# The low-weight product of an embedding projection split in two: a constant shift ahead of u, and 64 rows of upair

**Trace summary.** One profiled execution on the slowest core, in us unless ns is written; L12 is line 12 of the kernel. 1 busy time (PEld: TensorE's weight loads), 2 busy tenths in 40 slices (PEclk: granted clock), 3 DMA queues, 4 the chain that ended last, 5 costly groups with the idle time before them and its releaser, 6 DMA issues.

```text
span 612.1 us, 15659 instructions
## 1 busy us (share of the span) xinstructions
PE 503.5 (82%) x6247; PEld 388.7 (64%) x6247; DVE 509.1 (83%) x979; ACT 369.3 (60%) x833; POOL 412.9 (67%) x425
## 2 busy tenths in 40 slices
PE   2777676887798878999888889999789799996688
PEld 1555454765575656776666667767577677764465
DVE  6699999879879898788999998899989988986331
ACT  0357765677555666677657566776566666773132
POOL 6777777777777777777777777777777777710100
PEclk9979977778789999999989999999979799998679
DMA  7211212313433211513132212322232115120200
GB/s 243 61 26 29 63 28 64 112 32 93 72 86 75 63 28 28 126 39 83 29 81 65 65 27 70 60 70 43 66 79 64 25 28 104 29 67 39 55 1 0
DMA packets 60799, 37.01 MB, mean 60 GB/s; under 512 B 49636, under 2 KB 50612, under 8 KB 60472
## 3 DMA queue, kind: packets, MB, share of 16 engines
q1 hardware_dynamic: 45528, 21.54, 12.8%
q0 software_dynamic: 13472, 13.74, 11.8%
q10 hardware_dynamic: 1728, 0.74, 0.5%
HBM read 27.05 MB, written 8.93 MB: 59 GB/s over the span
## 4 chain that ended last, share of the span: by engine, by line
PE 61%; DVE 16%; issue 10%; ACT 9%; POOL 2%; DMA 1%; ACTq 1%; DVEq 0%
PE ps_b L548 21%; PE ps_u L482 9%; PE ps_y L493 8%; PE ps_z L504 5%; PE ps_t L467 5%; PE ps_y L494 4%; PE ps_t L459 4%; DVE var_y L943 3%; POOL emb L405 2%; DVE upair L916 2%; DVE tvec L952 2%; ACT ysq L670 2%; ACT ushift L664 2%; ACT upair L663 2%; PE ps_b L606 1%
## 5 line engine op out<-in xcount | busy, mean ns | idle before, releaser
L405 POOL DMA_INDIRECT emb<-in_table,ids x416 | 409.8, 985 | 129.2 <-issue 126.2
L493 PE MATMUL ps_y<-upair,wg_hi 128*128 128x512 f32 x128 | 64.8, 506 | 57.0 <-issue 42.9
L670 ACT ACTIVATE ysq<-ps_y 128x512 f32<-128x512 f32 x128 | 75.3, 589 | 60.2 <-PE ps_y L494 60.0
L916 DVE TENSOR_TENSOR upair<-ps_u,upair 64x512 fp32r<-64x512 f32 x128 | 88.2, 689 | 14.6 <-ACT ushift L664 10.2
L943 DVE TENSOR_REDUCE var_y<-ysq 128x16 f32<-128x512 f32 x128 | 86.3, 682 | 14.4 <-ACT ysq L670 11.8
L482 PE MATMUL ps_u<-mix,scaled 128*128 128x192 f32 (+4 forms) x512 | 93.0, 331 | 0.0
L482 PEld LDWEIGHTS ps_u<-mix,scaled 128*128 128x128 f32 x512 | 88.4, 216 | 0.0
L952 DVE TENSOR_TENSOR tvec<-ps_y,rstd_y 128x512 f32<-128x512 f32 x128 | 82.5, 687 | 2.2
L663 ACT ACTIVATE upair<-ps_u 64x512 fp32r<-64x512 f32 x128 | 75.7, 591 | 12.9 <-PE ps_u L482 11.2
L493 PEld LDWEIGHTS ps_y<-upair,wg_hi 128*128 128x128 f32 x128 | 25.0, 195 | 84.2 <-issue 66.2
L664 ACT ACTIVATE ushift<-ps_u 64x512 fp32r<-64x512 f32 x128 | 74.5, 582 | 0.0
(11 more groups left out here) (146 smaller groups left out, 785.6 us busy)
## 6 DMA issues: line engine op xcount, KB each, us to landing
pairs<-gram_now SPq DMA_DIRECT2D x16, 544.0 KB
emb<-in_table,ids POOLq DMA_INDIRECT x416, 2.5
dense<-in_dense SPq DMA_DIRECT2D x8, 512.0 KB
feat<-pairs SPq DMA_DIRECT2D x76, 32.0 KB
feat<-pairs SPq DMA_DIRECT2D x140, 16.0 KB
feat<-in_Wl SPq DMA_DIRECT2D x1, 1280.0 KB, 9.0
feat<-in_W SPq DMA_DIRECT2D x1, 1280.0 KB, 5.9
zn<-in_W SPq DMA_DIRECT2D x1, 512.0 KB, 9.9
```

Of the source, the lines that this page charges most:

```text
L405: nc.gpsimd.indirect_dma_start(emb[it % 2][:, i, g, :], None, a["table"], bass.IndirectOffsetOnAxis(ap=ids[:, it, g, i:i + 1], axis=0),).t ...
L493: pe.matmul(ps_y[g][:, :], wg_hi[:], upair[:, g, :], start=True, stop=False)
L670: nc.scalar.activation(ysq[:, g, :], ps_y[g][:, :], ACT.Square).then_inc(a_sq, 1)
L916: V.tensor_tensor(upair[DS:P, g, :], ps_u[DS * g:DS * g + DS, :], upair[0:DS, g, :].bitcast(F32), ALU.subtract).then_inc(d_lo_u, 1)
```

**Old kernel.**

| | before |
|---|---|
| median of 3 runs | 615.7 us (612.87 to 617.13) |
| profiled execution, its own time | 613.92 us |
| its span in the profile | 612.1 us |
| TensorE busy, matmuls | 503.5 us (82%) |
| TensorE busy, weight loads | 388.7 us (64%) |
| VectorE busy | 509.1 us (83%) |
| ScalarE busy | 369.3 us (60%) |
| GpSimd busy | 412.9 us (67%) |
| granted TensorE clock, mean | 0.93 |

**Computes.**

```python
x = layer_norm(dense_t @ Wd.T, gd, bd)
y = layer_norm(jnp.einsum('bnd,ed->bne', sparse_t, Ws), gs, bs)   # 64 -> 128, normalised over e
y = jnp.einsum('bne,pn->bep', y, Wsi)                            # 26 features -> 32
y = layer_norm(y, gsi, bsi)                                      # normalised over the 32
T = jnp.concatenate([x[:, None, :], jnp.swapaxes(y, 1, 2)], axis=1)
Z = jnp.einsum('bnd,bmd->bnm', T, T)
out = layer_norm(Z[:, TRIL_I, TRIL_J] @ Wl.T, gl, bl)[:, :384]
h = jnp.concatenate([out, r_dense_t], axis=1)
h = jnp.maximum(h @ W_top1 + b_top1, 0.0)
h = jnp.maximum(h @ W_top2 + b_top2, 0.0)
y = h @ W_top3
```

**Patch.** The projection has three products in place of two. The first multiplies wg_lo with ushift, which now has no group index, holds zeros in rows 0 to 63 and the constant shift rows below; it waits only for ps_y[g] to be free. The second multiplies the 64 low-weight rows of wg_lo with the high part of u in upair and waits for ScalarE. The third, wg_hi with upair, waits for VectorE's low part. ScalarE makes one copy of u instead of two. In the preparation one of two copies into ushift goes and a fill with zeros comes in.

```diff
--- before.py
+++ after.py
@@ -221,7 +221,7 @@
         prod = sb("prod", [P, 8, DS])
         var_s, std_s, rstd_s = sb("var_s", [P, 8]), sb("std_s", [P, 8]), sb("rstd_s", [P, 8])
         upair = sb("upair", [P, 2, 512], F32R)
-        ushift = sb("ushift", [P, 2, 512], F32R)
+        ushift = sb("ushift", [P, 512], F32R)
         ysq = sb("ysq", [P, 2, 512])
         var_y, std_y, rstd_y = sb("var_y", [P, 2, BS]), sb("std_y", [P, 2, BS]), sb("rstd_y", [P, 2, BS])
         tvec = sb("tvec", [P, 2, 2, 4, TW])
@@ -486,12 +486,13 @@
                 mm.then_inc(s_u, 1)
 
             def project(k, g):
-                pe.wait_ge(a_hi, 2 * k + g + 1)
-                pe.wait_ge(d_lo_u, 2 * k + g + 1)
                 if k:
                     pe.wait_ge(d_t, 2 * k + g - 1)
-                pe.matmul(ps_y[g][:, :], wg_hi[:], upair[:, g, :], start=True, stop=False)
-                pe.matmul(ps_y[g][:, :], wg_lo[:], ushift[:, g, :], start=False, stop=True).then_inc(s_y, 1)
+                pe.matmul(ps_y[g][:, :], wg_lo[:], ushift[:], start=True, stop=False)
+                pe.wait_ge(a_hi, 2 * k + g + 1)
+                pe.matmul(ps_y[g][:, :], wg_lo[0:DS, :], upair[0:DS, g, :], start=False, stop=False)
+                pe.wait_ge(d_lo_u, 2 * k + g + 1)
+                pe.matmul(ps_y[g][:, :], wg_hi[:], upair[:, g, :], start=False, stop=True).then_inc(s_y, 1)
 
             def gram_y(k, g):
                 pe.wait_ge(d_x, k + 1)
@@ -660,8 +661,7 @@
 
             def u_high(k, g):
                 act.wait_ge(s_u, k + 1)
-                nc.scalar.activation(upair[0:DS, g, :], ps_u[DS * g:DS * g + DS, :], ACT.Copy)
-                nc.scalar.activation(ushift[0:DS, g, :], ps_u[DS * g:DS * g + DS, :], ACT.Copy).then_inc(a_hi, 1)
+                nc.scalar.activation(upair[0:DS, g, :], ps_u[DS * g:DS * g + DS, :], ACT.Copy).then_inc(a_hi, 1)
 
             def square_y(k, g):
                 act.wait_ge(s_y, 2 * k + g + 1)
@@ -873,12 +873,13 @@
             split(link, V, shift_t[H, 0, :], wg_lo[H], bsr[H, :], shift_t[H, 1, :], shift_t[H, 2, :],
                   rowmask[H, 0:1], rowmask[H, 1:2])
             link(V.tensor_copy(shift_t[H, 0, 0:PJ], ps_y[1][H, 0:PJ]))
-            split(link, V, shift_t[H, 0, 0:PJ], ushift[H, 0, 0:PJ], shift_t[H, 0, 0:PJ], shift_t[H, 1, 0:PJ],
+            split(link, V, shift_t[H, 0, 0:PJ], ushift[H, 0:PJ], shift_t[H, 0, 0:PJ], shift_t[H, 1, 0:PJ],
                   shift_t[H, 2, 0:PJ], rowmask[H, 2:3], rowmask[H, 3:4])
-            link(V.tensor_copy(shift_t[H, 0, 0:PJ], ushift[H, 0, 0:PJ].bitcast(F32)))
-            for g in range(2):
-                link(V.tensor_copy(ushift[H, g, :].rearrange("p (s q) -> p s q", q=PJ),
-                                   shift_t[H, 0, 0:PJ].unsqueeze(1).to_broadcast([DS, BS, PJ])))
+            link(V.tensor_copy(shift_t[H, 0, 0:PJ], ushift[H, 0:PJ].bitcast(F32)))
+            link(V.tensor_copy(ushift[H, :].rearrange("p (s q) -> p s q", q=PJ),
+                               shift_t[H, 0, 0:PJ].unsqueeze(1).to_broadcast([DS, BS, PJ])))
+            link(V.tensor_scalar(ushift[0:DS, :], tvec[0:DS, 0].rearrange("p g t w -> p (g t w)")[:, 0:512], 0.0, None,
+                                 ALU.mult))
             dve.wait_ge(s_chain, chain[0])
             V.memset(var_s[:], 0.0).then_inc(dp, 1)
```

**Forecast.** No single engine was taken as the bound: the chain of waits ran through TensorE (61%), VectorE (16%) and ScalarE (9%). From 615.7 us, 2 for TensorE, 8 for the copy and 1 for the clock came off: about 605 us, range 592 to 618.

**Outcome.** New time over old: 1.0319, so slower.

| | before | after |
|---|---|---|
| median | 615.2 us (4 runs, 612.87 to 617.13) | 633.65 us (4 runs, 632.76 to 634.84) |
| ratio to before, 95% interval | | 1.0319 (1.0282 to 1.0356) |
| span in the profile | 612.1 us | 631.4 us |
| TensorE busy, matmuls | 503.5 us | 566.3 us |
| VectorE busy | 509.1 us | 508.1 us |

The page of the kernel after: the busy times, the chain that ended last, and groups (busy, mean ns of one | idle before it, releaser). L491 is the shift product, L493 the 64-row product, L495 the one with wg_hi.

A forecast was written before the change was run, and what follows sets the result against it.

The forecast's parts named there:

- A third product adds 0.23 us, 29 us in all.: TensorE, projection: a 512-column product following another adds 0.23 us to the chain; 128 of them are 29 us of new work.
- Where TensorE waits, the two early products hide.: TensorE before the projection: 77 waits averaging 0.74 us, 57.0 us in all, hide the two products ahead, 0.46 us.
- One product instead of two is left behind the low half of u: 0.23 us sooner.: TensorE, projection's end: 0.23 us sooner, 77 times, at most 18 us, some 14 us as not all waits are long enough.
- The second copy's place on the chain is worth 8 of its 12 us.: ScalarE's copy into ushift: dropping it takes about 12 us off the chain; 8 counted, as VectorE has little idle time.
- A denser TensorE keeps its clock.: TensorE: denser work could keep its granted clock, 0.93 on average, a little higher; 1 us counted.
- The way to the other side: Projection: VectorE's waits stay, 51 unwaited third products cost 12 us, short waits 4; about 626 us; slower by over 1%: 0.12.

**Why the prediction was wrong.**

The forecast was 605 us in a range of 592 to 618; the kernel took 633.65 us, 3.2% more than before.

**The main cause is the 64 rows of the new product.** A weight load with another row count than the product before it did not overlap that product: products with one row count follow each other at 0.23 us, and the 64-row product and its successor each started 0.42 to 0.43 us (median) after the one before. In the trace of the changed kernel each of the 256 loads concerned started only together with its own product, though some of them were also waiting for a part of u. With both waits for u put ahead of the 64-row product, so that no wait stands between it and its successor, the successor's load was still exposed in 128 of 128 cases. With the waits there, the same three products took 645.95 us (1.0549 of before) with 64 rows and 616.72 us (1.0059) with 128 rows, zeros filling the rest of the weights: 29.2 us for the rows alone. And in the kernel before, with nothing changed but 64 rows in place of 128 for its second product (the shift left out), the time rose to 640.64 us (1.0461, interval 1.0409 to 1.0513).

The Trainium skill, page "TensorEngine Tiling (Array Packing)", section "Key Properties", states that changing the tiling mode drains TensorE. By that rule, the trace agrees: at a granted clock of 1.00 the load after a change of rows had 0.24 us of idle time before it and began 0.43 us after the start of the product before it, and with two 64-row products in a row the second load began 0.11 us after the first product and was hidden in 128 of 128 cases.

Step by step:

- **"A third product adds 0.23 us, 29 us in all."** This step failed by its size. TensorE's busy time rose by 62.8 us. The price of 0.23 us was read from a pair of 128-row products, and the new product has 64. With 128 rows the term held: TensorE was busy 27.0 us more than before with three 128-row products and one copy of u, 30.8 us more than with two products and one copy.
- **"Where TensorE waits, the two early products hide."** Right in kind. Its idle time before the projection fell from 57.0 us to 10.4 us. With the second copy of u gone, going from two products to three of 128 rows, the shift product ahead of the waits, cost 5.8 us (610.94 to 616.72), with 30.8 us of busy time added. But hiding has a limit. The two early products were counted at 0.46 us, under the average wait of 0.74 us; the third product started 0.85 us (median) after the first. 62.8 us of work less 46.6 us of filled idle time leave 16.2 us, near the 19.3 us by which the span grew.
- **"One product instead of two is left behind the low half of u: 0.23 us sooner."** Half right. With both waits ahead of the 64-row product the kernel took 645.95 us, with the waits apart as in the change 633.65 us, so the early start is worth 12 to 14 us (12.3 by the times, 2.3% by the ratios, as the two were timed beside different executions of before). But what stands behind the arrival is a product with an exposed load, so that the gain only paid back part of the loss.
- **"The second copy's place on the chain is worth 8 of its 12 us."** Too much. With the copy dropped from the kernel before and nothing else changed in the loop (low weights times u left out), the time was 0.9969 of before, interval 0.9937 to 1.0, 3 us by the medians. ScalarE was busy 61 us less, not the 74.5 us that the copies' own durations add up to. TensorE's idle time before the projection stayed at 54.4 us, because the projection waits for VectorE's low part. The view put 19 waits of the kernel before down to ScalarE's second copy, but in all 128 projections this copy ended before the same group's low part was done, and in each of the 83 cases where TensorE was idle the product started about 0.10 us after the subtraction's end. One of them, in the kernel before:

```profile
...
302.02 0.58 ACT L664 ACTIVATE ushift<-ps_u 64x512 fp32r<-64x512 f32 x1
...
302.81 1.29 DVE L952 TENSOR_TENSOR tvec<-ps_y,rstd_y 128x512 f32<-128x512 f32 x2
...
304.13 0.69 DVE L916 TENSOR_TENSOR upair<-ps_u,upair 64x512 fp32r<-64x512 f32 x1
...
304.92 0.47 PE L493 MATMUL ps_y<-upair,wg_hi 128*128 128x512 f32 x1 [0.85 <-ACT ushift L664]
...
```

  The copy of this group ended at 302.60, the subtraction began when VectorE's work ahead of it was done (304.10) and ended at 304.82, and the product started at 304.92. A copy's share of the chain is no gain when the next thing waited for comes later.
- **"A denser TensorE keeps its clock."** The mean granted clock rose from 0.93 to 0.949. What that was worth, no run separates. Among the four executions of the changed kernel the one at 0.954 took 632.76 us and those at 0.943 took 634.09 and 634.84 us, so it is a matter of a few us.
- **The way to the other side**, about 626 us, had the right sign. Its first half, that the waits before the projection are VectorE's, was borne out. The other half was not: it counted unwaited projections at 0.23 us, and the row change was missing from it.

Four kernels in a row show where the time went, as ratios to before: the second copy dropped, two products of 128 rows, 0.9969; three products of 128 rows, the shift first and both waits behind it, 1.0059; the middle product on 64 rows, 1.0549; the wait for the low half moved behind that product, which is the changed kernel, 1.0319.

The interval that the prediction gave, 592 to 618 us, would have held the kernel with 128 rows at 616.72 us. That would have been luck in part, as the sum had too high a value for the copy, and at 1.0059 of before that kernel is no gain either.

**What to carry to other kernels.**

Price a product with the row count of its neighbours: a 64-row product among 128-row ones saves no time of its own (393 ns against 397 ns at the median where the load is hidden) and exposes two weight loads, its own and the next one's, here 0.20 us each per projection. If only half the rows carry data, fill the other rows of the weights with zeros and keep 128 rows, as long as the operand's other rows are finite and ready: here that cost the early start, as the product then needs both halves of u, and still saved some 17 us against the change (633.65 to 616.72). And when a copy leaves the chain, ask which wait would end next before counting its share as a gain.

**What the runs showed of the hardware that was not expected.**

- The load behind a change of rows waited for the product before it, in both directions: from 128 to 64 rows in 128 of 128 cases with the second product of the kernel before on 64 rows, from 64 to 128 rows in 128 of 128 cases with both waits ahead of the 64-row product; 0.24 us of idle time of the weight loads at a granted clock of 1.00.
- A change of columns did the same. In the kernel before, the first weights of the Gram products (tiles of 32 columns) follow the projection directly in 63 cases, and in all 63 their load started together with its own product, 0.33 us after the start of the projection's last product:

```profile
...
308.26 0.40 PE L494 MATMUL ps_y<-ushift,wg_lo 128*128 128x512 f32 x1
...
308.59 0.35 PEld L504 LDWEIGHTS ps_z<-tvec 128*32 128x32 f32 x32 [0.37 <-issue]
308.59 0.46 PE L504 MATMUL ps_z<-tvec 128*32 128x34 f32 x32
...
```

- A wait that is already met didn't do that. In the changed kernel the shift product stands behind a wait for ps_y[g]. Right behind a product on a full 128 x 128 tile of the dense layers' main loop (31 cases) or of the other group's projection (19 cases) its load was hidden in all 50; behind the Gram products with their 32 columns it was exposed in all 58. The instruction and its wait are the same, and only the tile of the product before it differs.
- The number of rows didn't change the time of 512 columns: the second of two 64-row products took 393 ns at the median, a 128-row one with a hidden load 397 ns in the kernel before.
